# Gathering the first three tiles of a GNN and FFN kernel's second stage beside the last pair of its first

**Profile.** How to read it: one execution, slowest core, us unless ns; L and a number is a source line. 1 busy time by engine, 2 the same in 40 slices (tenths; PEclk the granted TensorE clock), 3 DMA queues, 4 the chain that set the end, 5 groups by cost and what they waited for, 6 DMA issues and landing times.

```text
span 1972.0 us, 28823 instructions
## 1 busy us (share of the span) xinstructions
PE 1917.8 (97%) x9583; PEld 1612.4 (82%) x9583; DVE 1458.1 (74%) x3529; ACT 904.6 (46%) x1533; POOL 945.1 (48%) x963
## 2 busy tenths in 40 slices
PE   7999999999999999957999999999999999999999
PEld 6878888888888888846888888888888888888887
DVE  6888888888877677657777677677677677677775
ACT  4465555555555555534433333433343434343332
POOL 1623435445325400155665555656555655556640
PEclk9999999999999999979999999999999999999999
DMA  6634555555534544474333333333333333334311
GB/s 238 231 129 148 188 184 175 185 190 177 188 133 150 135 168 161 159 251 119 102 83 91 106 103 106 93 90 98 106 100 107 87 95 94 106 101 108 85 59 54
DMA packets 148969, 260.54 MB, mean 132 GB/s; under 512 B 56077, under 2 KB 75357, under 8 KB 148822
## 3 DMA queue, kind: packets, MB, share of 16 engines
q1 hardware_dynamic: 99478, 237.85, 34.6%
q0 software_dynamic: 49344, 20.85, 8.2%
HBM read 273.80 MB, written 129.74 MB: 205 GB/s over the span
## 4 chain that ended last, share of the span: by engine, by line
PE 91%; issue 2%; POOL 2%; DVE 1%; ACT 1%; DMA 0%; POOLq 0%; DVEq 0%; ACTq 0%
PE bo L1557 13%; PE bo L1561 13%; PE bo L1559 13%; PE bo L1417 11%; PE bo L1421 11%; PE bo L1419 11%; PE bt L1607 4%; PE bt L1428 3%; PE bo L1575 2%; PE bo L1571 2%; PE bo L1573 2%; PE bo L1597 2%; PE bo L1599 2%; PE bo L1601 2%; POOL wr_raw L760 1%
## 5 line engine op out<-in xcount | busy, mean ns | idle before, releaser
L864 POOL DMA_INDIRECT acc<-h_rows,row_now x308 | 502.0, 1630 | 102.7 <-issue 100.3
L1417 PE MATMUL bo<-wr_hi,left_hi 128*128 128x512 f32 x1008 | 399.2, 396 | 1.8 <-issue 0.9
L1421 PE MATMUL bo<-wr_hi,left_lo 128*128 128x512 f32 x1008 | 393.3, 390 | 0.0
L1419 PE MATMUL bo<-wr_lo,left_hi 128*128 128x512 f32 x1008 | 392.3, 389 | 0.0
L740 POOL TENSOR_TENSOR xpw<-xpin,neg_half 128x1 f32<-128x1 f32 x79 | 71.6, 906 | 465.6 <-DVE xpin L1725 465.5
L1557 PE MATMUL bo<-wr_hi,sum_hi 128*128 128x512 f32 x624 | 247.8, 397 | 3.1 <-DVE sum_lo L2172 3.1
L1559 PE MATMUL bo<-wr_lo,sum_hi 128*128 128x512 f32 x624 | 244.1, 391 | 0.0
L1561 PE MATMUL bo<-wr_hi,sum_lo 128*128 128x512 f32 x624 | 243.9, 391 | 0.0
L1421 PEld LDWEIGHTS bo<-wr_hi,left_lo 128*128 128x128 f32 x1008 | 189.2, 188 | 40.2
L1417 PEld LDWEIGHTS bo<-wr_hi,left_hi 128*128 128x128 f32 x1008 | 189.4, 188 | 39.9 <-issue 2.0
L1419 PEld LDWEIGHTS bo<-wr_lo,left_hi 128*128 128x128 f32 x1008 | 189.6, 188 | 37.1
(11 more groups left out here) (235 smaller groups left out, 4269.2 us busy)
## 6 DMA issues: line engine op xcount, KB each, us to landing
xn<-x SPq DMA_DIRECT2D x79, 512.0 KB, 4.0
r_rows<-xn SPq DMA_DIRECT2D x79, 512.0 KB
acc<-r_rows SPq DMA_DIRECT2D x79, 512.0 KB, 4.5
out<-acc SPq DMA_DIRECT2D x79, 512.0 KB
h_rows<-hrow SPq DMA_DIRECT2D x144, 256.0 KB, 4.0
acc<-h_rows,row_now POOLq DMA_INDIRECT x308
wr_raw<-w_t SPq DMA_DIRECT2D x16, 256.0 KB, 6.3
piece<-base_t SPq DMA_DIRECT2D x64, 64.0 KB, 2.8
```

Of the source, the lines that this page charges most:

```text
L864: nc.gpsimd.indirect_dma_start(to[:], None, h_dram, bass.IndirectOffsetOnAxis(ap=at, axis=0), bounds_check=NPAD - 1, oob_is_err=False, com ...
L1417: nc.tensor.matmul(ps, left_hi[n][:, k, :], wr_hi[n][:, k, :], start=False, stop=False, skip_group_check=True)
L1419: nc.tensor.matmul(ps, left_hi[n][:, k, :], wr_lo[n][:, k, :], start=False, stop=False, skip_group_check=True)
L1421: last = nc.tensor.matmul(ps, left_lo[n][:, k, :], wr_hi[n][:, k, :], start=False, stop=(k == 3), skip_group_check=True)
```

**Starting point.**

- median of three runs: 1973.25 us
- profiled execution, its time: 1974.31 us
- its span in the trace: 1972.0 us
- TensorE matmul (PE) busy: 1917.8 us (97%)
- VectorE (DVE) busy: 1458.1 us (74%)
- ScalarE (ACT) busy: 904.6 us (46%)
- GpSimd (POOL) busy: 945.1 us (48%)

**Task.**

```python
x = x + gnn(layernorm(x), edges)        # x is 10000 x 1024
x = x + ffn(layernorm(x))
def gnn(x, edges, W, b):                # 5000 edges and a loop at each node
    h = x @ W.T + b
    norm = deg_inv_sqrt[row] * deg_inv_sqrt[col]
    return segment_sum(norm[:, None] * h[col], row)
def ffn(x):                             # base, shared rank 16, top 2 of 6 experts of rank 16
    return x @ base_W.T + base_b + shared(x) + routed(x)
```

**Change tried.** The gathers of the first three tiles are issued while the last pair is being computed, from the table without the last pair's rows (144 rows, from LATE on). What these 144 rows bring is taken on chip: VectorE builds for each of the three tiles a 128 x 144 matrix of how often each late row is wanted, TensorE transposes it and multiplies it in plain float32 with the late rows of h, and VectorE adds the result. In the last pair and behind it, splits of weights move to other places on ScalarE and VectorE, as do the stores and loads of the rest and the order of products. At the head the first tile's first products wait for each half by itself, and at the end the last pair's products, adds and stores stand in another order.

```diff
--- before.py
+++ after.py
...
 HEAD = 7
 PAIRS = (TILES - HEAD) // 2
+EARLY = 3
+LATE = (TILES - 2) * P
+LATE_ROWS = N - LATE
...
         acc = [sb(f"acc{q}", [P, D], F32, o) for q, o in enumerate(
             [row_at, xn_free[1], xn_free[2], xn_free[3], xn_free[4], tail_at, xn_free[0],
              xn_free[5]])]
-        g = [sb(f"g{q}", [P, D], F32, o) for q, o in enumerate((xn_free[3], xn_free[4], tail_at))]
+        g_first = sb("g_first", [P, D], F32, tail_at)
         g_side = [sb(f"g_side{t}", [P, D], F32, w_end + 16 * HALF + 32 * HALF * t)
                   for t in range(2)]
+        late = [sb(f"late{t}", [P, D], F32, w_end + 24 * HALF + 32 * HALF * t) for t in range(2)]
+        late_i = sb("late_i", [P, LATE_ROWS], I32, a21_at)
+        late_f = sb("late_f", [P, LATE_ROWS], F32, a21_at + 576)
+        edges_f = sb("edges_f", [P, EARLY, ROUNDS], F32, a21_at + 1152)
+        chosen = sb("chosen", [P, EARLY, LATE_ROWS], F32, a11_at)
+        choose_row = [sb(f"choose_row{t}", [n, EARLY, P], F32, w_end + 8 * HALF * t)
+                      for t, n in enumerate((P, LATE_ROWS - P))]
         at[0] = hrow_at
         bl_lo, o = place("bl_lo", [KLOW, 3, HALF], F32R)
...
                 if p == PAIRS - 1:
                     sp.wait_ge(done, product_at(p, B21))
                     load_right(B21)
+                    rest_stored(sp, p)
+                    load_rest(Pair(0, 0), 1)
                 store_part(p, C21)
             store_part(PAIRS - 1, C12)
             for v in range(4):
                 sp.wait_ge(part_stored[v], 16 * PAIRS)
-            sp.wait_ge(pair_r_ok, 2 * PAIRS)
-            for a, z in ((0, KLOW - 1), (KLOW - 1, KLOW)):
-                sp.dma_start(bl_raw[a:z, 0:2, :].rearrange("p v n -> p (v n)"),
-                             b_low[a:z, :]).then_inc(bl_in, 16)
             rest_stored(sp, PAIRS - 1)
             sp.wait_ge(rows_ready, 1)
             for t in range(2):
                 store_rest(PAIRS - 1, t)
+            sp.wait_ge(late_done, 1 + 2 * EARLY)
+            sp.wait_ge(y_lo_ok, 1)
+            for a, z in ((0, KLOW - 1), (KLOW - 1, KLOW)):
+                sp.dma_start(bl_raw[a:z, 0:2, :].rearrange("p v n -> p (v n)"),
+                             b_low[a:z, :]).then_inc(bl_in, 16)
             def store_out(s, a, t, v):
                 sp.wait_ge(f_ok, f_at(s.pair(a), v))
...
+                n = t * ROUNDS + r
+                return row_now[0][:, n:n + 1]
+            def all_stored():
+                for v in range(4):
+                    pool.wait_ge(part_stored[v], 16 * PAIRS)
+            pool.wait_ge(s3_ok, PAIRS)
+            nc.gpsimd.iota(late_i[:], pattern=[[1, LATE_ROWS]], base=LATE, channel_multiplier=0) \
+                .then_inc(consts, 1)
             pool.wait_ge(first_set, PAIRS)
-            nc.gpsimd.memset(g[2][:], 0.0).then_inc(g_zeroed, 1)
-            rest_stored(pool, PAIRS - 1)
-            for q in range(2):
-                nc.gpsimd.memset(g[q][:], 0.0).then_inc(g_zeroed, 1)
-            pool.wait_ge(done, product_at(PAIRS - 1, S3))
-            for t in range(2):
-                nc.gpsimd.memset(g_side[t][:], 0.0).then_inc(g_zeroed, 1)
-            pool.wait_ge(g_zeroed, 5)
+            nc.gpsimd.memset(g_first[:], 0.0).then_inc(g_zeroed, 1)
             pool.wait_ge(row_copied, 3)
+            spills = pool.value_load(spill_flag[0:1, 0:1], min_val=0, max_val=1)
+            pool.wait_ge(g_zeroed, 1)
             pool.wait_ge(r_in[DEEP - 1], 16)
             pool.wait_ge(r_in[0], 32)
-            spills = pool.value_load(spill_flag[0:1, 0:1], min_val=0, max_val=1)
             for q in range(2):
                 pool.wait_ge(h_stored[q], 16 * ((HEAD - 1 - q) // 2 + 1))
             for v in range(4):
-                pool.wait_ge(part_stored[v], 16 * PAIRS)
+                pool.wait_ge(part_stored[v], 16 * (PAIRS - 1))
+            carry_wait(14)
+            add_rows(acc[0], row_first[:, 0:1], g_begun[0], LATE)
+            put_rows(g_first, row_first[:, 1:2], g_begun[1])
+            add_rows(acc[1], slot_of(0, 0), g_fill[0], LATE)
+            pool.wait_ge(done, product_at(PAIRS - 1, A12))
+            nc.gpsimd.memset(g_side[0][:], 0.0).then_inc(g_zeroed, 1)
+            pool.wait_ge(g_begun[0], 16)
+            carry_wait(32)
+            add_rows(acc[0], row_first[:, 2:3], g_begun[0], LATE)
+            pool.wait_ge(g_begun[1], 16)
+            carry_wait(33)
+            add_rows(g_first, row_first[:, 3:4], g_begun[1], LATE)
+            pool.wait_ge(g_zeroed, 2)
+            carry_wait(34)
+            put_rows(g_side[0], slot_of(0, 1), g_aside[0])
+            add_rows(acc[2], slot_of(1, 0), g_fill[1], LATE)
+            pool.wait_ge(done, product_at(PAIRS - 1, S3))
+            nc.gpsimd.memset(g_side[1][:], 0.0).then_inc(g_zeroed, 1)
+            pool.wait_ge(g_fill[0], 16)
+            carry_wait(4)
+            add_rows(acc[1], slot_of(0, 2), g_fill[0], LATE)
+            pool.wait_ge(g_zeroed, 3)
+            carry_wait(35)
+            put_rows(g_side[1], slot_of(1, 1), g_aside[1])
+            pool.wait_ge(g_aside[0], 16)
+            carry_wait(5)
+            add_rows(g_side[0], slot_of(0, 3), g_aside[0], LATE)
             with pool.If(spills > 0):
...
-            carry_wait(14)
-            add_rows(acc[0], row_first[:, 0:1], g_first[0])
-            for q in range(3):
-                put_first(q, g_first[q])
+            power(0)
+            pool.wait_ge(g_fill[1], 16)
+            carry_wait(6)
+            add_rows(acc[2], slot_of(1, 2), g_fill[1], LATE)
+            pool.wait_ge(g_aside[1], 16)
+            carry_wait(7)
+            add_rows(g_side[1], slot_of(1, 3), g_aside[1], LATE)
+            all_stored()
             pool.sem_inc(rows_ready, 1)
-            for t in range(2):
-                add_tile(z0, 0, t, 0, g_fill[t])
-                put_aside(t, 1, slot_of(t, 1))
-            power(0)
-            for t in range(2):
-                pool.wait_ge(g_fill[t], 16)
-                carry_wait(32 + 2 * t)
-                add_tile(z0, 0, t, 2, g_fill[t])
-                pool.wait_ge(g_aside[t], 16)
-                carry_wait(33 + 2 * t)
-                add_rows(g_side[t], slot_of(t, 3), g_aside[t])
             rest_in(z0, 1)
...
                 weigh_part(p, C21, A22)
-            act.wait_ge(weights_in[7], 48)
-            nc.scalar.activation(narrow_hi[:], narrow_raw[:], ACT.Copy).then_inc(rest_hi_ok, 1)
-            right_high(T1)
             right_high(B21)
-            act.wait_ge(bl_in, 32)
-            nc.scalar.activation(bl_hi[:, 0:2, :], bl_raw[:, 0:2, :], ACT.Copy) \
-                .then_inc(rest_hi_ok, 1)
+            right_high(B22)
+            def late_rows(t, h):
+                act.wait_ge(late_done, 1 + 2 * (1 + t) + h + 1)
+                nc.scalar.activation(late[t][:, half(h)], late_bank[1 + t][h][:], ACT.Copy) \
+                    .then_inc(late_out, 1)
+            act.wait_ge(done, product_at(PAIRS - 1, S4))
+            for t, h in ((0, 0), (0, 1), (1, 0)):
+                late_rows(t, h)
             def norm(n, a, *waits):
...
                     .then_inc(y_begun, 1)
             norm(0, 0)
+            late_rows(1, 1)
             for v, n in ((0, A11), (1, A12)):
                 y_high(-1, n, bt[v][:], (za_done, v + 1))
-            right_high(B22)
             act.wait_ge(y_done, 1)
             nc.scalar.activation(third_bank[1][:], first_bank[1][:], ACT.Copy).then_inc(y_begun, 1)
+            act.wait_ge(bl_in, 32)
+            nc.scalar.activation(bl_hi[:, 0:2, :], bl_raw[:, 0:2, :], ACT.Copy) \
+                .then_inc(rest_hi_ok, 1)
+            narrow_out(-1, 1)
+            rest_stored(act, PAIRS)
+            right_high(T2)
+            norm(1, 1, (za_done, 2))
+            first_row2(0, ((y_done, 3),))
+            exponent(-1, 1)
+            first_row_right2(0, 4)
+            norm(2, 2, (za_done, 4))
             act.wait_ge(bl_step_ok, 1)
             nc.scalar.activation(bl_hi[:, 2, :], bl_raw[:, 2, :], ACT.Copy).then_inc(rest_hi_ok, 1)
-            right_high(T2)
-            narrow_out(-1, 1)
-            norm(1, 1, (za_done, 2))
-            exponent(-1, 1)
-            first_row2(0, ((y_done, 3),))
-            first_row_right2(0, 4)
-            norm(2, 2, (za_done, 4))
             hidden_high(-1, 1)
             second_row2(0, ())
...
             pe.wait_ge(ident_ok, 1)
             transpose_rows(0)
-            pe.wait_ge(u_hi_ok, 2)
-            pe.wait_ge(u_lo_ok, 2)
             for k in range(KB):
+                pe.wait_ge(u_hi_ok, 1 + k // 4)
+                pe.wait_ge(u_lo_ok, 1 + k // 4)
                 pe.wait_ge(w_hi_ok, 2 * (k + 1))
...
                 pe.wait_ge(left_lo_ok, left_at(p, A11))
                 pe.wait_ge(first_set, p + 1)
                 product(p, A11).then_inc(done, 1)
+            def late_part(t, v):
+                of, h = PARTS[v]
+                pe.wait_ge(part_ok[v], PAIRS)
```

(169 more changed lines are left out.)

57 lines of the change are left out of this document (29 added, 28 removed).

**Effect.** Run time stayed within half a per cent, down by 0.42%.

The changed kernel takes 1965.79 us (median of 5 runs, 1963.95 to 1967.42) against 1973.25 us: a ratio of 0.9958, 95% interval 0.9948 to 0.9969, or 7.5 us less. The sum had 22.5 us, and the range ended at 1960: the time lies above it. The profiled execution took 1967.42 us, the longest of the five and 1.6 us above their median.

What follows compares the result with a forecast made beforehand. The prediction took TensorE standing still at the boundary between the stages as the bound. Gains of 13 us (start), 4.5 (clock), 3 (later waits) and 2 (head and end) sum to 22.5 us: 1951 us, between 1943 and 1960.

Steps and rivals of the forecast that it cites:

- Gathers beside the last pair, the wait dissolved: Stage boundary: gathering three tiles beside the last pair shortens the serial chain behind TensorE's 22.6 us wait; 13 us gained.
- The rival: Between 835 and 850 DMA is already at 0.98; added gathers delay loads, TensorE waits, kernel about 1980 us; slower: chance 0.04.
- First transposes at 866, 13 us earlier: Start of the second stage: its first transposes, at 879.23 before, come at 866 with the shorter chain; 13 us gained.
- The second term: Twelve plain float32 products of 512 columns at the boundary: some 6 us, perhaps double, holding TensorE until 864 to 868.
- 4.5 us from the clock: Ten microseconds behind the first transposes, at granted clock 0.56 before, run at full clock: about 4.5 us gained.
- 3 us from the later waits: Second and third tiles, gathered early too, shrink two later TensorE waits (5 us): 3 us gained, new VectorE waits taken off.
- 2 us from head and end: Reordered start and end of the kernel: an estimated 2 us gained together.

**Why the gain was a third of the forecast.**

The change did what its mechanism says, and the kernel became 7.5 us faster (1965.79 against 1973.25 us). The main cause, outright: TensorE's one long wait, 22.6 us for the first normalised tile, fell to 3.5 us, but 11.65 us of new products and 1.7 us of later end of the first stage stand in its place, so that the first transposes come 5.75 us earlier (873.48 against 879.23) and not 13. Some 1.4 us more come at the reordered end of the kernel (1029.9 against 1031.2 us from the fifth transposes on). Behind the first transposes nothing came back: first to fifth took 62.4 us against 61.5.

Point by point:

- **Gathers beside the last pair, the wait dissolved: right.** The rival, that gathers at a DMA share near 1 stall the last pair and end at 1980 us, did not come about. The last pair's products end 1.7 us later. Among what was added there are 1.0 us of waiting for VectorE's selection matrices (where the kernel before waited 0.9 us for ScalarE), 0.6 us of their transposes and the first late product.
- **First transposes at 866, 13 us earlier: this step failed, by 7.5 us.** The chain to the first tile was counted from the last pair's own rows alone, so that the tile's second round of gathers stood at nothing. In fact that round could be issued only when the first had landed, from 857.17 on, and was added at 866.2, at a DMA share above 1.0 until then; the tile was ready 3.5 us behind the products. The second term, twelve products of the last pair's rows, was mis-sized: put at 6 us, "perhaps double", by the rate of transposes, they took 12.7 us (24 instructions, two for each product, about 0.53 us each at the full clock), which holds TensorE to 870.0. Three chains end within four microseconds there: with the products cut to 64 columns the transposes stayed at 873.3, and without the second gathers they came at 872.4, held by weights that ScalarE splits first. With the gathers left out and those weights moved, on a relieved VectorE, they came at 869.8, right behind the products. So the right size of the products alone would not have given the start.
- **4.5 us from the clock: wrong in the main.** The step took the ten microseconds behind the first transposes to run at the full clock, as TensorE is busy before them. The granted clock there was 0.73 against 0.57, some 1.6 us by these two figures; the transposes ran at 1.97 us again as before, and over the stretch from the first to the fifth the clock was 0.87 against 0.88, as it fell again behind later waits. That the wait of 3.5 us brought the clock down is not shown. The transposes took 1.97 us, the half-clock time, in six other traces too, behind waits from 0 to 9.7 us. In two of them the clock fell while the products of the last pair's rows still ran: with these cut to 64 columns, and with the start freed (the first tile's second gathers left out and ScalarE's splits of weights moved behind it). With VectorE relieved alone (fewer subtractions and shorter adds) it fell as the products ended. With the start freed and VectorE relieved it stayed up in the execution traced. Whether these plain float32 products bring the clock down was not tried.
- **3 us from the later waits: did not come.** The crowding of VectorE was named and taken for a small deduction. VectorE has 48.77 us of work in the 62.36 of this stretch, 2.2 us more than before, in turns with TensorE and ScalarE. With five subtractions made copies, four adds cut short, and one split on ScalarE moved, VectorE had 39.65 us, the stretch took 56.75 us, and the kernel 1961.92 us; moving that split alone gave 1966.35 us. So the earlier tile found the same queue on VectorE. The 62.4 us are not proof of a loss against 61.5: they are of the longest of five runs, and in the five other traces with all of VectorE's work the stretch took 59.0 to 61.2 us.
- **2 us from head and end: 1.4 us came at the end, nothing at the head.** The first product starts at 11.57 instead of 12.74 us, then TensorE waits 1.0 us for the next split of weights, and in the middle of the first stage the two traces stand level (the same transposes at 707.54 and 707.56).

The shortfall in the two profiled executions is 16.2 us (22.5 less 6.3): 7.2 us at the first transposes (13 less 5.75), 8.3 us behind them, 0.6 us at the two ends. Of the 8.3 us about 1.6 may be of the one execution, which lies that much above the median (an estimate, from 1967.42 and 1965.79).

What each half is worth rests on the medians: VectorE relieved gave 3.9 us, the start freed 2.7 us (not clear of the spread by itself), both together 1959.11 us, 6.7 us below the changed kernel and clear of it. The share of the start beside a relieved VectorE (1959.11 against 1961.92) is not clear of the spread either. How the 3.9 us divide between the copies and the adds was not tried, nor was a cheaper form of the late products on top of the freed start.

**What to carry to other kernels.**

A wait of TensorE for a serial chain is worth no more than the next chain behind it: before moving work out of the longest, write down when every other engine would be ready for the same tile, and add the new work of TensorE itself to that list. What is filled with new products is not gained, and whether the clock is up behind them has to be read from the trace. Where an idle stretch is shortened at its front, look at the busy time of the helping engine in the stretch behind it (here VectorE's 48.77 us in 62.36); the earlier start can queue up there, and then the engine has to be relieved together with the start.

**What the runs showed of the hardware.**

A product of 512 columns in plain float32 took two instructions of 0.53 us, 1.06 us, where one with operands in the rounded float32 type took 0.23 us: 4.6 times as long, and not the twice that the transposes suggest (0.11 us for 128 columns in plain float32). They took the same whether 128 or 16 rows took part (0.636 and 0.640 us for one instruction in the profile, in which they overlap). The Trainium skill, page "FP8 and Floating Point Precision", section "TensorE Precision Notes", counts four passes through the array for true float32; this trace agrees roughly, with its 4.6.

The granted clock fell to 0.50 during these plain float32 products in the execution traced with the start freed (the first tile's second gathers left out, ScalarE's splits of weights moved behind it), with TensorE at 6.80 of 6.80 us busy in the profile and no idle time since the last pair's products; the 22 instructions that took 11.65 us elsewhere took 17.28 us. It also fell during them where they were cut to 64 columns. In the trace that differs from the freed start only behind it (VectorE relieved as well) it stayed at 1.00. The Trainium skill, page "TensorE: Matmul & The Clock Gate", section "What's actually happening", has the clock throttled by default and released by activity; here it fell in a stretch that the profile shows as fully busy, and the measurement decides. Why it did was not tried.
